# Graph network kernel: the ring of destination rows is allocated over two parts, and its first two groups are gathered in the earlier part

**Profiler page.** How to read it: one execution, slowest core, us unless ns; L and a number is a source line. 1 busy time by engine, 2 the same in 40 slices (tenths; PEclk the granted TensorE clock), 3 DMA queues, 4 the chain that set the end, 5 groups by cost and what they waited for, 6 DMA issues and landing times. The chain is left out here.

```text
span 3544.6 us, 38519 instructions
## 1 busy us (share of the span) xinstructions
PE 1381.6 (39%) x4538; PEld 832.6 (23%) x4538; DVE 2667.6 (75%) x12392; ACT 1820.7 (51%) x7247; POOL 2358.3 (67%) x2420
## 2 busy tenths in 40 slices
PE   0011221002553554555530355577773343333331
PEld 0001010001222541222210122355552111333221
DVE  7886574614997986999978599578875886777775
ACT  0000221502882225888853488488884886555553
POOL 7775775677775537777751577377775775577776
PEclk9997555556777876777765677688886555655665
DMA  2222442223544653444422544355443444556552
GB/s 59 63 53 87 126 134 57 75 77 74 157 144 143 192 148 93 132 130 132 131 85 90 160 152 141 98 150 151 146 136 91 151 155 129 97 99 99 96 100 50
DMA packets 239683, 406.14 MB, mean 115 GB/s; under 512 B 54230, under 2 KB 162444, under 8 KB 238026
## 3 DMA queue, kind: packets, MB, share of 16 engines
q1 hardware_dynamic: 156498, 255.04, 21.1%
q0 software_dynamic: 78208, 140.93, 20.0%
q10 hardware_dynamic: 4856, 8.93, 0.8%
HBM read 230.49 MB, written 177.24 MB: 115 GB/s over the span
## 5 line engine op out<-in xcount | busy, mean ns | idle before, releaser
L1519 POOL DMA_INDIRECT big<-sums,s_dstart_i x392 | 374.8, 956 | 137.6 <-issue 131.5
L2353 POOL DMA_INDIRECT out_rows<-g_result,s_scatter x196 | 207.4, 1058 | 88.9 <-issue 57.7
L1464 POOL DMA_INDIRECT back<-record,edge_of x196 | 190.1, 970 | 90.4 <-issue 57.6
L2685 POOL DMA_INDIRECT v_y<-mixed,dst_gather x196 | 189.7, 968 | 90.5 <-issue 46.9
L2353 POOL DMA_INDIRECT out_rows<-v_result,d_scatter x196 | 196.7, 1004 | 75.2 <-issue 55.4
L910 POOL DMA_INDIRECT gd_ring<-in_x,dst_gather x196 | 185.9, 949 | 91.0 <-issue 57.6
L616 POOL DMA_INDIRECT big<-in_x,src_gather x196 | 190.3, 971 | 67.7 <-issue 61.2
L2396 POOL DMA_INDIRECT big<-mixed_m,src_gather x196 | 187.3, 956 | 67.0 <-issue 59.4
L1107 POOL DMA_INDIRECT big<-hidden,src_start_i x196 | 187.6, 957 | 63.6 <-issue 57.9
L1110 POOL DMA_INDIRECT aj<-hidden_aj,dst_start_i x196 | 187.9, 959 | 59.7 <-issue 58.5
L1648 PE MATMUL psum<-s_space,big 128*128 128x128 f32 x588 | 107.7, 355 | 235.7 <-DVE s_space L1641 157.2
(11 more groups left out here) (638 smaller groups left out, 6726.4 us busy)
## 6 DMA issues: line engine op xcount, KB each, us to landing
zc_x<-in_x SPq DMA_DIRECT2D x38, 625.0 KB
out_rows<-zc_result SPq DMA_DIRECT2D x38, 625.0 KB
zn_x<-in_x SPq DMA_DIRECT2D x36, 625.0 KB
out_rows<-zn_result SPq DMA_DIRECT2D x36, 625.0 KB
sums<-big SPq DMA_DIRECT2D x12, 1848.0 KB, 10.2
hidden<-h_hid SPq DMA_DIRECT2D x28, 462.0 KB
x_dst<-gd_ring SPq DMA_DIRECT2D x28, 448.0 KB
hr_keys<-sorted_keys SPq DMA_DIRECT2D x28, 448.0 KB
```

Source lines behind the costliest of these rows:

```text
L1464: gp.indirect_dma_start(out=self.B["back"][:, t, :], out_offset=None, in_=self.B["record"], in_offset=bass.IndirectOffsetOnAxis(ap=self.B[ ...
L1519: gp.indirect_dma_start(out=big[:, t, :], out_offset=None, in_=B["sums"][layer], in_offset=bass.IndirectOffsetOnAxis(ap=B["s_dstart_i"][:, ...
L2353: gp.indirect_dma_start(out=B["out"], out_offset=bass.IndirectOffsetOnAxis(ap=B[name][:, t:t + 1], axis=0), in_=result[c % 2][:, g, :], in ...
L2685: gp.indirect_dma_start(out=ys[c % 2][:, g, :], out_offset=None, in_=B["mixed"], in_offset=bass.IndirectOffsetOnAxis(ap=B["dst_start_t"][: ...
```

**Starting point.**

| | before |
|---|---|
| time, median of 3 runs | 3547.96 us (3546.59 to 3548.48) |
| time of the profiled execution | 3546.3 us |
| its span in the profile | 3544.6 us |
| mean granted TensorE clock | 0.697 of full speed |
| busy: VectorE | 2667.6 us (75%) |
| busy: GpSimd | 2358.3 us (67%) |
| busy: ScalarE | 1820.7 us (51%) |
| busy: TensorE | 1381.6 us (39%) |
| gathers of source rows (L616), 196 | 190.3 us busy, 67.7 us idle before them |
| gathers of destination rows (L910), 196 | 185.9 us busy, 91.0 us idle before them |

**Reference program.**

```python
src, dst = edge_index                                  # 25,000 each, dst sorted
def hconv(x, W, att, b, row, col):                     # row = src, col = dst
    xw = x @ W
    logits = leaky_relu((xw @ a_i)[row] + (xw @ a_j)[col], 0.2)
    alpha = segment_softmax(logits, col, N)
    edge_feat = B_inv * segment_sum(alpha * xw[row], col, N)
    out = D_inv * segment_sum(alpha * edge_feat[col], row, N)
    return out + b
out1 = prelu(hconv(x, W1, att1, b1, row, col), a)
x = layernorm(x + prelu(hconv(out1, W2, att2, b2, row, col) + x, a))
h = gelu(concat(x[src], edge_attr) @ W1 + b1)          # edge network
agg = segment_sum(h @ W2 + b2, dst, N)
x = layernorm(x + layernorm(x + agg) * gamma + beta)
```

**Patch.** The ring is now allocated ahead of both parts and handed to them. In `indices` three of the four scratch tiles `fs` and the tile `swapped`, which holds the choices that the merge made, no longer have memory of their own: `swapped` lies in tiles 0 to 15 of the ring, `fs[0]` to `fs[2]` in tiles 16 to 27. When the source rows have landed and VectorE has signalled `restored`, GpSimd gathers the first two groups of destination rows (14 tiles) into tiles 0 to 13 and waits until they are there. `gather_dst` starts with tile 14; its waits for arrived tiles count one round less.

```diff
@@
+AHEAD = 2
@@ program
-        indices(nc, B)
-        gather_dst(nc, B)
+        with ExitStack() as both:
+            ring = both.enter_context(nc.sbuf_tensor("gd_ring", [P, RING, D], F32))
+            indices(nc, B, ring)
+            gather_dst(nc, B, ring)
@@ indices
-        fs = [sb(f"f{n}", [P, MERGED]) for n in range(4)]
+        rest = ring[:, 16:RING, :].rearrange("p r d -> p (r d)")
+        fs = [rest[:, n * MERGED:n * MERGED + MERGED] for n in range(3)] + [sb("f3", [P, MERGED])]
...
-        swapped = sb("swapped", [P, 16, WIDE], F16)
+        swapped = ring[:, 0:16, :].rearrange("p r d -> p (r d)").bitcast(F16).rearrange("p (s w) -> p s w", w=WIDE)
...
             groups_in(gp, big_in)
+            gp.wait_ge(dst_in, 32)
+            gp.wait_ge(restored, 1)
+            for t in range(AHEAD * G):
+                gp.indirect_dma_start(out=ring[:, t, :], out_offset=None, in_=B["x"],
+                                      in_offset=bass.IndirectOffsetOnAxis(ap=B["dst_gather"][:, t:t + 1], axis=0))\
+                  .then_inc(ahead, 16)
+            gp.wait_ge(ahead, 16 * AHEAD * G)
...
             unswapped(0, low, high, None, to).then_inc(r_home, 1)
             dve.wait_ge(r_back, 1)
+            dve.sem_inc(restored, 1)
@@ gather_dst
-        ring = ctx.enter_context(nc.sbuf_tensor("gd_ring", [P, RING, D], F32))
...
                 for g in range(G):
-                    dve.wait_ge(ring_in[quarter * G + g], (c * 2 + half) * 16 + 16)
+                    wait(dve, ring_in[quarter * G + g], (c * 2 + half) * 16)
...
-            for t in range(T):
+            for t in range(AHEAD * G, T):
...
-                if group >= 2:
-                    gp.wait_ge(ring_in[half * G + t % G], 16 * (group // 2))
+                if group >= 4:
+                    gp.wait_ge(ring_in[half * G + t % G], 16 * (group // 2 - 1))
...
-                    sp.wait_ge(ring_in[(q % 2) * G + g], 16 * (q // 2) + 16)
+                    wait(sp, ring_in[(q % 2) * G + g], 16 * (q // 2))
```

More of the change, by code:

```diff
@@ L504, in loads, with indices @@
        .then_inc(sem, 16)
-def indices(nc, B):
+def indices(nc, B, ring):
     with phase(nc) as ctx:
@@ L549, in indices @@
         big_in = [sem(f"big{n}") for n in range(2)]
+        restored, ahead = sem("restored"), sem("ahead")
         weights = Weights(nc, ctx, B, merge, zeros)
@@ L853, in groups_in, with gather_dst @@
         gp.wait_ge(landed[n], 16 * G * (C // 2))
-def gather_dst(nc, B):
+def gather_dst(nc, B, ring):
     big, ai, aj, rows_ = B["big"], B["ai"], B["aj"], B["rows_"]
```

**Effect.** The edit hardly moved the run time (-0.24%).

The changed kernel takes 3539.03 us (median of 10 runs, 3536.54 to 3541.01) against 3548.22 us (10 runs of the kernel before). The ratio is 0.9976, 95% interval 0.9968 to 0.9984: about 8.5 us faster by the ratio and 9.2 us by the medians, where 17.5 us was forecast. The time lies 2 us above the upper end of the stated range.

What follows compares the result with a forecast made beforehand. The prediction took GpSimd's gather pitch of 1.25 us to bound the gather part. Moving 14 gathers into idle time saves 14 x 1.25 = 17.5 us, nothing counted against it: 3548.0 - 17.5 = 3530.5 us, between 3527 and 3537.

Steps and rivals of the forecast that it cites:

- GpSimd sets the pace of the gather part: Gather part: GpSimd issues 196 gathers at a pitch of 1.25 us; taking out 14 saves 17.5 us.
- The index part should end where it did: Index part: 14 moved gathers start at about 264, have landed by about 284, some 6 us before VectorE is done.
- 31.58 us of idleness: GpSimd, from its last index-part gather at 260.31 to the next part's first at 292.86: idle stretch taking the moved gathers.
- Everything behind the ring moves up together: Gather part: dot products, the stored record, 26 record gathers and the bare rows' end all come earlier with the 17.5 us.
- VectorE has waiting to give: Gather part: VectorE waits 89.6 us for ring rows, about five times what is needed.
- The stated way to no gain: Gather part: bare rows' chain through VectorE, ScalarE and TensorE already sets the pace; time stays 3548; chance of same 0.05.
- The later parts shift as a block: Parts behind the gather part: they start behind a barrier and should all shift together, with no further change counted.

**Why the forecast gain came in half.**

The main cause: GpSimd closes each of the two parts with a drain, and the change put the first of these drains on the path and made the second longer. In the index part the drain now starts at 286.0, when the moved gathers have landed, and lasts 8.07 us, 3.9 us past VectorE's signal at 290.2; the next part's first gather starts 2.9 us later (295.78 against 292.86). In the gather part the closing drain, on the path in both kernels, grew from 3.24 to 8.87 us, 5.6 us. Together that is 8.5 of the 17.5 us; 17.5 - 8.5 = 9.0, and the medians differ by 9.2. That the two agree so closely is partly luck: in the profiles the 26 record gathers took 1.3 us less than before, and the part behind 3 us more. With both drains left out, the part behind starts at 566.16 in the changed kernel and at 584.60 in the kernel before: 18.4 us apart, the whole forecast gain, and the kernels take 3523.29 and 3545.72 us.

Point by point:

- *GpSimd sets the pace of the gather part, so 14 gathers fewer make it 17.5 us shorter.* Right: from first to last ring gather it took 244.4 us before and 226.8 after, 17.7 less.
- *The index part should end where it did, since the moved gathers have landed by 284, 6 us before VectorE is done.* Wrong, and the first of two steps that failed. The gathers were issued at 263.8 to 281.5 as said, but GpSimd's wait for their rows ended at 285.9, 1.9 us later than reckoned, and the forecast took the landing for the end of GpSimd's part. The row that would have warned was in the trace of before: a drain of 6.92 us at 263.1, hidden inside the 31.58 us of idleness that the prediction counted as free. Behind a landing at 284 a drain of that length would have ended at 290.9, just with VectorE; the later landing and 1.1 us more of drain made it 294.1. The free stretch ended not at VectorE's last operation but a drain's length ahead of it. With one group moved, which leaves time for the drain (274.6 to 282.1), the next part's first gather came at 293.22, 0.4 us later than before, and the kernel took 3540.39 us, as much as with two within the intervals.
- *Everything behind the ring moves up together.* Right as far as the first record gather, 14.8 us earlier (the 17.7 less the 2.9 of the late start). Wrong for the part's end, 10.5 us earlier: the second failed step is that the gather part's closing drain, which the forecast put at no change, grew by 5.6 us; the record gathers ahead of it took 1.3 us less. With an added drain in GpSimd's idle time before the record gathers the closing one took 2.18 us and the kernel 3536.12 us.
- *VectorE has waiting to give, so it doesn't become the limit.* Right: of 89.6 us of waiting for ring rows 73.3 are left. The stated way to no gain, a pace set by the bare rows' chain, did not happen.
- *The later parts shift as a block.* Only roughly, in one profile of each kernel: 10.5 us at the gather part's end, 7.5 behind the next part (629.47 to 621.93, as that part took 44.0 and not 41.0 us), 9.9 in the spans.

Two sentences of the Trainium skill bear on the failed steps. The skill's page "Perfetto Trace Analysis", in the section "DMA Instruction — SWDGE (GPSIMD)", says that the profiled end of such an instruction is when its descriptors are made and not when the data have moved; the traces agree, with 0.94 us of busy time for a gather whose rows landed after a median of 2.6 us, and show that the engine isn't free for a barrier even when the rows have landed: the drain of 8.07 us began behind the landing. The skill's page "VectorE: DVE Perf Modes", in "The DRAIN you can't avoid", gives about 12 ns, on all five engines, for drains of the runtime's preamble and postamble; those that close the index part here are the program's own, and of them SyncE's took 7 and VectorE's 17 ns, but GpSimd's 8066.

What sets a drain's length is only half known. In the index part it was 6.92, 7.49 and 8.07 us behind 196, 203 and 210 gathers, 0.082 us for each more. One more row of these traces fits: ahead of the 114th gather GpSimd pauses for 2.1 us, which the profile puts down to no semaphore, and 83, 90 and 97 gathers follow the pause. That is 0.083 us for each, and 0.084 for the 24 gathers of a later part (2.01 us) and the 26 behind the added drain (2.18 us). A later part has a pause of 5.3 us at the same place and a drain of 6.91 us behind its 196 gathers. It looks as if a drain paid 0.083 us for each gather not yet paid for on the way; no run tested that, and a part with 148 gathers and 3.15 us shows no pause that fits. In the gather part the drain was 3.24 us behind both 222 and 215 gathers and 8.87 behind 208, so a count alone doesn't give it, and no such pause was found among its ring gathers; leaving out the index part's drain alone left it at 8.88. Why two groups ahead lengthen it and one does not stays open.

**What to carry to other kernels.**

An engine's idle stretch ahead of a barrier isn't all free: look at what its sequencer does there (the releaser at the line that closes the part, and that line's own view) and leave room for it behind the moved work. In the first five parts of this kernel that was a drain of 2.0 to 8.9 us on GpSimd behind 24 to 222 indirect DMAs, and moving gathers lengthened one that was on the path. Moving all that fits by issue and landing need not bring more than moving less: seven gathers brought here as much as fourteen, within the intervals.

**What the runs showed of the hardware.**

- GpSimd's closing drain took 3.2 to 8.9 us in the two parts, and in other parts it repeats: 2.01, 3.15 and 6.91 us at the ends of the three parts behind the gather part, before and after the change alike.
- A drain written into the program had to be paid too: it made a gap of 7.35 us between two runs of gathers 8.4 us long, and took 6.7 us off the next drain.
- Leaving the closing drains of two parts out took 15.7 us off the changed kernel by the medians; the traces show 11.8 us of it at the gather part's end.
- The part behind the gather part varies. From its first GpSimd operation to the first record gather of the part that follows, it took 40.2 to 41.0 us in three of the seven profiles and 44.0 to 44.7 in four: 41.0 in the kernel before and 44.7 in the same kernel without the two closing drains, but 44.0 in the changed kernel (577.98 to 621.93) and 40.2 in that without them (566.16 to 606.34). So the 3 to 4 us between two such profiles follow neither the change nor the drains; what sets them stays open.
